# A transformer block with positional-bias attention on 8 cores: feed-forward in one block with the attention, loads of a head issued singly

### What is the reference?

```python
h = layernorm(x) * (1 + ca) + sa                    # x: 4 x 2048 x 256
k, v, q = split(h @ w_in.T)                         # 16 heads of 16
logits = q @ k.T / 4 + bias[h, i - j]               # bias: sum of 16 bumps of i - j
x = x + ga * (softmax(logits) @ v)
h = layernorm(x) * (1 + cb) + sb
g = silu(fp4(h) @ fp4(w_gate).T) * (fp4(h) @ fp4(w_up).T)   # 704 columns
x = x + gb * (fp4(g) @ fp4(w_down).T)
# fp4: in blocks of 16, scale = max|x| / 6, round x / scale to the E2M1 grid
# ca, sa, ga, cb, sb, gb: silu(c) @ wmod, with |ga|, |gb| at least 0.25
```

### Which lines change?

Both parts now stand in one block: the feed-forward's tiles take over the memory of the raw weights and the attention's accumulators. The turns of the gate and up weights move behind the last step, with ScalarE to copy them. The layer norm of the first 512 rows no longer waits for the last step's reciprocal. The hidden rows of tile t are quantised with the input of tile t+2, and the last tile is quantised in two pieces. The out rows of a step are turned after the tenth logits tile instead of the fourteenth. A head's stacks and bias windows are issued one by one over two steps, each as a logits tile starts.

```diff
-        SHIFT_AT, OUT_AT = 2 * QUAD - 2, 4 * QUAD - 2
+        SHIFT_AT, OUT_AT = 2 * QUAD - 2, 3 * QUAD - 2
...
+            LAG = 2
...
+            p_t = p_log.rearrange("p (u b) c -> p u (b c)", u=2)
+            p_gu = p_max.rearrange("p b c -> p (b c)")
+            p_dn = p_acc
...
-            f_jobs = [("gate and up", f, t, min(GT, t + TG)) for f in range(FC) for t in range(0, GT, TG)] + [
-                ("down", None, t, min(FT, t + TG // FC)) for t in range(0, FT, TG // FC)]
-            assert len(f_jobs) <= 2 * LEAD * NQ
+            down_jobs = [("down", None, t, min(FT, t + TG // FC)) for t in range(0, FT, TG // FC)]
+            f_jobs = down_jobs + [("gate and up", f, t, min(GT, t + TG)) for f in range(FC) for t in range(0, GT, TG)]
+            DOWN = len(down_jobs)
+            LATE = len(f_jobs) - DOWN
...
-                    for h in range(-1, H):
+                    for at in range(0, P, COLS):
+                        load_bias(1, at)
+                    sp.wait_ge(s_row, measured(NC - 1, ITEMS - 1))
+                    load_max_table(sp, 2)
+                    for h in range(H - 2):
                         last = NC * h + NC - 1
-
-                        if h + 3 < H:
-                            sp.wait_ge(s_row, measured(last + LEAD, ITEMS - 1))
-                        if 0 <= h and h + 2 < H:
-                            sp.wait_ge(s_shst[(last + 2) % 2], 16 * len(SIDES) * ((last + 2) // 2 + 1))
-                        if h + 3 < H:
+                        now, then = last + 1, last + 2
+                        more = h + 3 < H
+                        started(last, NT - 1)
+                        for n in range(3):
+                            started(now, 2 * n)
+                            load_bias(h + 2, n * COLS)
+                        shift_landed(now + 1)
+                        if more:
+                            sp.wait_ge(s_row, measured(then, ITEMS - 1))
                             load_max_table(sp, h + 3)
-
-                        if 0 <= h and h + 2 < H:
-                            sp.wait_ge(s_log, logged(last, NT - 1))
-                            if h + 3 < H:
-                                load_stacks(sp, h + 3)
-                            load_bias(h + 2)
+                        started(then, 0)
+                        load_bias(h + 2, 3 * COLS)
+                        if more:
+                            load_keys(sp, h + 3, 0)
+                            started(then, 2)
+                            load_queries(sp, h + 3, 0)
+                            load_keys(sp, h + 3, 1)
+                            started(then, 4)
+                            load_queries(sp, h + 3, 1)
...
+                    for k in range(DOWN, len(f_jobs)):
+                        turn_weights(k)
...
+                    for t in range(-LAG, T - 1):
+                        pe.wait_ge(s_q, t + LAG + 1)
+                        if t == -LAG:
+                            pe.wait_ge(s_oc, STEPS)
+                        if t + LAG < T:
+                            after(pe, s_txc, t + LAG - 1)
+                            after(pe, s_tc, t - 1)
+                            to_rows(t, 0, FC).then_inc(s_tx, 1)
+                        if t >= 0:
+                            after(pe, s_tc, t - 1)
+                            to_rows(t, FC, FC + FULL)
+                            if t + LAG < T:
+                                pe.wait_ge(s_txc, t + LAG + 1)
+                            to_rows(t, FC + FULL, FC + FT).then_inc(s_t, 1)
+                        if t + LAG < T:
+                            gate_up(t + LAG)
+                        if t >= 0:
+                            pe.wait_ge(s_tc, t + 1)
+                            if t == 0:
+                                pe.wait_ge(s_acc, STEPS)
+                            after(pe, s_res, t)
+                            down(t, 0, FT).then_inc(s_dn, 1)
+                    for piece, (k0, k1) in enumerate(((0, FULL), (FULL, FT))):
+                        pe.wait_ge(s_q, T + LAG + piece)
+                        after(pe, s_tc, T - 2)
+                        to_rows(T - 1, FC + k0, FC + k1).then_inc(s_t, 1)
+                    pe.wait_ge(s_res, T - 1)
+                    pe.wait_ge(s_tc, T)
+                    down(T - 1, 0, FULL)
+                    pe.wait_ge(s_tc, T + 1)
+                    down(T - 1, FULL, FT).then_inc(s_dn, 1)
...
-                    copy_acc(STEPS - 1)
-                    copy_out(STEPS - 1, bank_of(STEPS, 0))
-
                     act.wait_ge(s_lnvar, 1)
                     nc.scalar.activation(ln_tmp[:, 1, 0:TPC], ln_tmp[:, 4, 0:TPC], ACT.Sqrt).then_inc(s_lnsqrt, 1)
+                    copy_acc(STEPS - 1)
...
+                    act.wait_ge(s_fstep, FSTEPS * len(f_pieces))
+                    act.wait_ge(s_lnrow, 1)
+                    normalise(0)
+                    copy_out(STEPS - 1, bank_of(STEPS, 0))
+                    normalise(1)
+                    for k in range(DOWN, len(f_jobs)):
+                        which, f, t0, t1 = f_jobs[k]
+                        act.wait_ge(s_ft, k + 1)
+                        nc.scalar.copy(wguT[:, f, t0 * P:t1 * P], p_max[:, k % MAX_SLOTS, 0:(t1 - t0) * P]).then_inc(s_guc, 1)
+
+                    for t in range(-LAG, T - 1):
+                        u = t % 2
+                        if t + LAG < T:
+                            if t == 0:
+                                act.wait_ge(s_ln, 1)
+                            if t + LAG + 2 < T:
+                                normalise(t + LAG + 2)
+                            act.wait_ge(s_tx, t + LAG + 1)
+                            after(act, s_gu, t + 1)
+                            nc.scalar.copy(qT[:, u, 0:D], p_t[:, u, 0:D]).then_inc(s_txc, 1)
+                        if t >= 0:
+                            act.wait_ge(s_t, t + 1)
+                            after(act, s_dn, t - 1)
+                            copy_full(u)
+                            copy_rest(u).then_inc(s_tc, 1)
+                        if t == -LAG:
+                            act.wait_ge(s_var2, 1)
+                            nc.scalar.activation(ln_tmp[:, 1, TPC:T], ln_tmp[:, 4, TPC:T], ACT.Sqrt).then_inc(s_sqrt2, 1)
+                        if t + LAG < T:
+                            act.wait_ge(s_gu, t + LAG + 1)
+                            after(act, s_hh, t + LAG)
+                            nc.scalar.activation(gs[:], p_gu[:, 0:FF], ACT.Silu).then_inc(s_gs, 1)
+                    u = (T - 1) % 2
+                    act.wait_ge(s_dn, T - 2)
+                    act.wait_ge(s_t, T)
+                    copy_full(u).then_inc(s_tc, 1)
+                    act.wait_ge(s_t, T + 1)
+                    copy_rest(u).then_inc(s_tc, 1)
...
-                    reciprocal(STEPS - 1)
                     dve.wait_ge(s_lnbn, 1)
                     ln_statistics(dve, chain(dve, s_lnstep), 0, TPC, s_lnvar, s_lnsqrt, 1)
+                    dve.sem_inc(s_lnrow, 1)
...
+                    dve.wait_ge(s_fstep, FSTEPS * len(f_pieces))
+                    for t in range(-LAG, 0):
+                        dve.wait_ge(s_inp, t + LAG + 1)
+                        quantise(t, 0, D, t + LAG)
+                        if t == -LAG:
+                            reciprocal(STEPS - 1)
+                    dve.wait_ge(s_xup, STEPS)
+                    for t in range(TPC, T):
+                        last = nc.vector.bn_stats(ln_stat[:, t, :], X[:, t, :])
+                    last.then_inc(s_bns, 1)
+                    dve.wait_ge(s_bns, 1)
+                    ln_statistics(dve, chain(dve, s_chain2), TPC, T, s_var2, s_sqrt2, 1)
+                    dve.sem_inc(s_ln, 1)
+                    for t in range(T - 1):
+                        dve.wait_ge(s_gs, t + 1)
+                        nc.vector.tensor_tensor(src[:, D:], gs[:], p_gu[:, FF:FW], ALU.mult).then_inc(s_hh, 1)
+                        if t >= 2:
+                            residual(t - 2)
+                        if t + LAG < T:
+                            dve.wait_ge(s_inp, t + LAG + 1)
+                        dve.wait_ge(s_hh, t + 1)
+                        quantise(t, 0 if t + LAG < T else D, QW, t + LAG)
+                    t = T - 1
+                    dve.wait_ge(s_gs, t + 1)
+                    for piece, (lo, hi) in enumerate(((D, FULL_AT), (FULL_AT, QW))):
+                        nc.vector.tensor_tensor(src[:, lo:hi], gs[:, lo - D:hi - D], p_gu[:, FF + lo - D:FF + hi - D],
+                                                ALU.mult).then_inc(s_hh, 1)
+                        residual(t - 2 + piece)
+                        dve.wait_ge(s_hh, t + 1 + piece)
+                        quantise(t, lo, hi, t + LAG + piece)
+                    residual(t)
...
-                    finish(STEPS - 2)
-                    group_sums(STEPS - 1)
-                    finish(STEPS - 1)
...
-            LAG = 3
-            LN_TURN = -2
...
```

(166 more changed lines are left out.)

158 lines of the change are left out of this document (12 added, 146 removed).

### What does the profiler show before the change?

One profiled execution on the slowest core, in us unless ns is written; L12 is line 12 of the kernel. 1 busy time (PEld: TensorE's weight loads), 2 busy tenths in 40 slices (PEclk: granted clock), 3 DMA queues, 4 the chain that ended last, 5 costly groups with the idle time before them and its releaser, 6 DMA issues. The chain is left out here.

```text
span 574.9 us, 18970 instructions; the slowest of 8 cores (564.7 to 574.9 us)
## 1 busy us (share of the span) xinstructions
PE 510.1 (89%) x7842; PEld 216.3 (38%) x7842; DVE 473.0 (82%) x1361; ACT 358.7 (62%) x719; POOL 219.4 (38%) x440
## 2 busy tenths in 40 slices
PE   2899679899989999999999999899999924599996
PEld 2566532233323333333333333233333301255563
DVE  6766558898969999999999999799896228889983
ACT  6388201687858888888887887688787731122220
POOL 4144205323555676676687333233223122213000
PEclk9899855799989999999999999899999975989997
DMA  8734682106243362363363363350620000000000
GB/s 237 249 111 146 177 189 60 55 3 151 56 98 89 66 150 80 76 151 86 69 153 89 64 152 89 65 145 10 151 58 3 2 1 0 0 10 10 19 19 18
DMA packets 22614, 48.26 MB, mean 84 GB/s; under 512 B 4736, under 2 KB 14208, under 8 KB 22528
## 3 DMA queue, kind: packets, MB, share of 16 engines
q1 hardware_dynamic: 20480, 46.90, 32.5%
q0 software_dynamic: 2048, 0.15, 0.3%
HBM read 40.92 MB, written 5.96 MB: 82 GB/s over the span
## 5 line engine op out<-in xcount | busy, mean ns | idle before, releaser
L792 DVE CUSTOM_DVE_ANT_0 part_out<-p_max,sum_tab 128x512 bf16<-128x512 f32 x512 | 324.8, 687 | 31.3 <-PE p_max L612 30.7
L768 ACT ACTIVATE probs<-p_log 128x512 f32<-128x512 f32 x512 | 266.4, 605 | 72.8 <-PE p_log L630 72.2
L612 PE MATMUL p_max<-k_st,q_st 48*32 48x512 f16 x2048 | 189.2, 402 | 3.8 <-DMA q_st<-q_scr 2.2
L630 PE MATMUL p_log<-bias_win,pick 64*32 64x512 f16 x2048 | 161.5, 383 | 3.4 <-issue 3.4
L621 PE MATMUL p_log<-q_st,k_st 50*32 50x512 f16 x2048 | 162.0, 386 | 0.5 <-ACT probs L768 0.5
L642 PE MATMUL p_acc<-probs,v_st 128*17 128x512 f32 x1024 | 137.3, 604 | 1.0 <-issue 0.8
L621 PEld LDWEIGHTS p_log<-q_st,k_st 50*32 50x32 f16 x2048 | 44.6, 92 | 121.5 <-ACT probs L768 104.2
L612 PEld LDWEIGHTS p_max<-k_st,q_st 48*32 48x32 f16 x2048 | 51.5, 92 | 57.4 <-DVE part_max L792 39.0
L873 POOL DMA_DIRECT2D q_st<-shiftT x64 | 37.1, 579 | 72.9 <-ACT shiftT L758 72.6
L630 PEld LDWEIGHTS p_log<-bias_win,pick 64*32 64x32 f16 x2048 | 52.5, 93 | 24.5 <-issue 5.7
L1124 PE MATMUL p_gu<-wguT,qT 128*128 128x512 f32 (+1 forms) x96 | 42.2, 592 | 1.3 <-DVE src L1066 1.3
(11 more groups left out here) (115 smaller groups left out, 570.8 us busy)
## 6 DMA issues: line engine op xcount, KB each, us to landing
bias_win<-g_scr SPq DMA_DIRECT2D x64, 190.0 KB, 7.3
sum_tab<-g_scr SPq DMA_DIRECT2D x16, 736.0 KB, 5.4
k_st<-k_scr SPq DMA_DIRECT2D x32, 192.0 KB, 6.2
k_scr<-part SPq DMA_DIRECT2D x8, 384.0 KB, 3.3
q_st<-q_scr SPq DMA_DIRECT2D x32, 96.0 KB, 6.4
X<-in_x SPq DMA_DIRECT2D x4, 512.0 KB, 12.3
q_scr<-part SPq DMA_DIRECT2D x4, 384.0 KB, 3.1
f_raw<-in_w_gu SPq DMA_DIRECT2D x1, 1408.0 KB, 14.3
```

The source lines that it names most:

```text
L612: last = nc.tensor.matmul(p_max[lo:lo + COLS, max_slot(s, x), :], q_st[side:side + STACK, b, at + lo:at + lo + COLS], k_st[side:side + STA ...
L630: last = nc.tensor.matmul(p_log[lo:lo + COLS, bank_of(i, POS_LOG[kt]), :], pick[side:side + ROWS, :], bias_win[side:side + ROWS, buf(i), y ...
L768: nc.scalar.activation(probs[:, kt, :], p_log[:, bank_of(i, POS_LOG[kt]), :], ACT.Exp).then_inc(s_prob, 1)
L792: nc.vector.tensor_tensor_reduce(out=part_out[:, max_slot(s, x), :], in0=p_max[:, max_slot(s, x), :], in1=sum_tab[:, buf(s), at:at + CH], ...
```

### How fast was the old version?

| | before |
|---|---|
| median of 3 runs | 573.86 us (573.47 to 574.31) |
| the profiled execution | 576.68 us, span 574.9 us on the slowest core |
| TensorE busy | 510.1 us (89%) |
| VectorE busy | 473.0 us (82%) |
| ScalarE busy | 358.7 us (62%) |
| exponentials of the attention | 512 of 605 ns |
| maxima on VectorE | 512 of 687 ns |

### What happened to the run time?

Change in run time: -3.3%.

| | before | after |
|---|---|---|
| timed executions, median (range) | 573.66 us (570.2 to 574.31) | 553.69 and 553.91 us |
| ratio, 95% interval | | 0.9666 (0.960 to 0.9732) |
| profiled execution: time, span of its slowest core | 576.68 us, 574.9 us | 553.69 us, 551.8 us |
| span, mean of 8 cores | 568.4 us | 550.0 us |
| first to last exponential, mean of 8 cores (range) | 357.8 us (354.8 to 361.5) | 350.2 us (349.3 to 350.7) |

Two of the four executions of the changed kernel had one pair of cores at a lower granted clock and took 564.67 and 564.35 us; all that follows leaves such pairs out. Stretches between exponentials and products are taken from start to start throughout.

A forecast was written before the change was run, and what follows sets the result against it. A chain of short waits, not an engine, was taken to bound the kernel between the last attention step and first feed-forward tile. Seam 13, moved turns 2 and tail 1 summed to 16 us: likeliest 558 us, range 552 to 566.

The forecast's parts named there:

- 13 us in the seam: Between last attention step and first feed-forward tile: first gate-and-up product and first full quantise come about 12 to 14 us earlier.
- 2 from the moved turns: Attention's last steps: 22 weight turns leave TensorE's full steps, estimated to give back 1 to 2 us.
- 1 at the tail: End of the feed-forward: one 256-column quantise fewer and the last tile in two pieces save 1 us.
- some 5 us for the border: Between attention and feed-forward: removing the border of two blocks, where ScalarE starts only at 472.67, saves some 5 us.
- some 2 for the out rows that are turned earlier: Step 30's out rows go four tiles earlier, so the layer norm can start about 2 us earlier.
- its forecast times: Seam: first normalise 464, first quantised tile 470, first gate-and-up product 471 to 474, first full quantise 479 to 482.
- the 7.6 us I took from rows at the low clock: Seam: 22 weight turns, at 0.69 us for two, take about 7.6 us beside the first tile's quantising.
- I expect no gain from the loads: Attention: loads land in 6.2 and 6.4 us, about the time left before the next step; at most a short wait.
- The strongest way that I named to the other side: Attention: a stack landing 1.4 us late at each of 13 heads, 18 us in all, giving 576 us; slower 0.04.
- 5.64 us of down products half overlap: Kernel's end: with the last tile split, its 5.64 us of down products half overlap; little saved, counted within 1 us.

### Why was the prediction right, and where it was not?

The prediction was 558 us, from 13 us in the seam, 2 from the moved turns and 1 at the tail; the measured 553.8 us lies in its range. The seam was sized well, the tail was read wrongly, and a gain in the loads was not forecast at all. That 16 us were forecast and 19.9 measured is in part luck: the loads gave 5 us or more that the sum did not have, while the early out rows cost 3.8 in the attention and the end grew by 1.8 in place of giving 1.

**The main cause of the gain is the seam, as forecast.** From the last exponential of the attention to the first gate-and-up product it shrank by 12.4 us (22.9 to 10.5 us); all in all the cores gain 18.4 us in the mean (568.4 to 550.0 us), with 7.6 from the attention and 1.8 lost at the end. The forecast of 13 us named two pieces: some 5 us for the border between the two blocks and some 2 for the out rows that are turned earlier. The profiles show 5.0 and 2.0. The rest was in its forecast times without a name: 1.9 us in which the layer norm stood behind the last step's reciprocal, and 3.9 us in which TensorE's program turned the second tile's input ahead of the first tile's products. With the border put back, and with it the order in which the last step's work stands ahead of the first normalise, the seam was 20.0 us and the kernel took 563.1 to 563.7 us. In that run 5.77 us pass between the last work of one block and the first of the next; 3.7 us more are the last step's work, which was not in the way before the change. The step "some 5 us for the border" held.

**The out rows: one side seen.** Turning the out rows of a step four tiles earlier was said to bring the layer norm some 2 us forward. It does: with them late the seam was 12.2 us. The price was missed: the attention takes 350.2 us with early out rows and 346.4 with late ones. Why the steps get longer was not settled.

**The weight turns: right mechanism, size too small.** Moving the turns of the gate and up weights out of the attention was estimated at 1 to 2 us, and the sum took 2. The step with the turns fell from 13.2 to 10.2 us, and the kernel with the turns put back alone took 555.99 to 557.73 us, 2.75 us more. In the seam the turns cost nothing: they took 3.2 us, at a granted clock of 1.00, not the 7.6 us I took from rows at the low clock, and TensorE still waited 2.97 us for the first quantised tile.

**The loads: the step "I expect no gain from the loads" failed.** I judged the burst by whether a head's stack lands before its step, and it did. What it costs lies elsewhere: a head's nine loads, some 2.1 MB, fill the DMA engines for about 8 us, and TensorE stands at their end without a wait in the program, 1.67 us between the third and fourth of four like products in one case, and then runs at the lower clock (0.64 us a product in place of 0.39). With the burst put back alone the kernel took 560.7 to 562.6 us, and the attention 355.6 us in place of 350.2. In the kernel before, with its late out rows, the loads cost more by an estimate: 346.4 us and 3.3 for the turns (13.2 against 9.9 us with late out rows) leave some 8 of its 357.8. The strongest way that I named to the other side, stacks landing late when issued singly, did not show: the loads land in about 4 us.

What ends these pauses is the arrival of TensorE's next instructions; the timing of the packets shows it, though no run moved the instructions alone. An instruction queue brings 62 packets of 16,384 bytes, and TensorE runs 7842 matmuls, 126.5 to a packet. With the burst put back, TensorE has 18 pauses of over 0.5 us without a wait on the eight cores from 100 to 440 us. They stand ahead of only seven matmuls of the program, whose distances are multiples of 126.5 to 127, and each ends 1.2 to 1.7 us after a packet of that queue has ended. On all eight cores one stands behind the first 1610 matmuls: there the packet ended 1.4 to 1.7 us ahead of the next matmul, and in the changed kernel, which has a single such pause (0.57 us, elsewhere) in place of 18, it ended 2.2 to 4.3 us ahead. The kernel before has 17, with the same lags. The rival, that the burst delays the store of the row shifts, fell: with the burst issued behind that store the kernel still took 559.0 to 560.1 us, with pauses of 1.9 us and more. The Trainium skill, Runtime: NRT & Kernel Launch, section Instruction fetch mechanics, says that an engine's instructions come in blocks of 16 KiB over a DMA queue of its own and that the fetch is hidden, as instructions are issued more slowly than blocks arrive. By the first half the trace agrees (62 packets of 16,384 bytes); by the second half there would be no pause, and here the measurement decides: with bursts of loads the fetch is not always hidden.

**The tail: the step "5.64 us of down products half overlap" failed.** Quantising the last tile in two pieces was counted as a gain of 1 us; from the first gate-and-up product to the end the kernel lost 1.8 (91.2 to 93.0 us). The split of the last tile lets VectorE hand over 512 of 704 columns early, but TensorE's program has the turns of the second piece ahead of the first products, so all twelve products run behind the last quantise, in 5.38 us. The diff shows that order, and I read past it. With the eight first products moved ahead of those turns the kernel took 550.1 to 551.5 us, and VectorE's wait for the last product fell from 5.7 to 6.2 us, by core, to 2.4 to 3.8 us. So the split had paid only its cost: the last tile's quantising, 6.4 us before (558.14 to 564.5), took 8.6 us (534.68 to 543.27).

### What carries over to other kernels?

A load that lands in time can still cost time: look at the DMA row over a few steps, and where it swings between 9 and 0, look for pauses that the profile puts down to issue, and spread the loads. At a seam between two stages, follow the chain from the last result to the first product, and let no border and no work of another tile stand in it; work of an engine that waits there anyway can cost nothing, as the 22 weight turns did here (a seam of 10.5 us with and without them). Splitting a last tile helped here only when TensorE's program order, too, took the first piece through its products before the second.

### Hardware behaviour not expected

- Nine loads at once (page: 2 x 192, 2 x 96, 4 x 190 and 736 KB) held up an engine that neither issues them nor waits for them, by up to 2.1 us at a time with the burst put back and 3.1 us in the kernel before, always where a new block of its instructions was due. Spread over two steps, the same bytes took 28.3% of the 16 engines' time from 100 to 440 us in place of 35.7%.
- How many such pauses a core has, and how long, differs: in the kernel before, core 0 has none of over 0.5 us and 355.2 us of attention, core 1 has 4.2 us of them and 361.5. They are not all of its 6.7 us of scatter (core 5, with 2.9 us, took 354.8); with singly issued loads 1.4 us are left.
- Between two blocks on one core lie 5.1 us (before) and 5.8 us (border put back) in which no engine works; the trace records no DMA packet in either gap.
